# Experts on the two chosen experts of each token only, through DRAM slots, instead of all eight on every token

## The chip, the cores and the metric

The kernel runs on one core of one Trainium2 chip, in one launch, in 32-bit floats. The metric is the device time of the launch in microseconds (us). TensorE is PE in the profile, VectorE DVE, ScalarE ACT, GpSimd POOL, and SyncE (SP) issues the DMAs of the kernel before.

## The reference, cut to what matters

Four parts follow each other, each `x = x + layernorm(part(layernorm(x)))` on x of 8 x 512 x 128: a windowed attention, a two-layer local transformer, a gated recurrence, and a mixture of experts. The change touches the last two, which share one function. The recurrence, per batch row b and time t (8 rows, 512 steps):

```
h_tilde = tanh(c_t + r_t * (u * s));  s = z_t * s + (1 - z_t) * h_tilde
```

The experts (E = 8, K = 2, D = 128, H = 512), for each of the 4096 tokens x:

```
scores = softmax(x @ Wg + bg);  topk_probs, topk_idx = top_k(scores, 2)
h  = gelu(x @ W1[e] + b1[e])           # for every expert e
eo = h @ W2[e] + b2[e]
out = sum over the two chosen e of topk_probs * eo[e]
```

The reference computes all eight experts for each token and then takes two, with exact gelu. Only the two chosen are needed for the result. Which experts a token chooses is known only at run time.

## The kernel before, in words

Everything is written by hand with semaphores; each engine runs its own list of instructions strictly in order. `recurrence_and_experts` (from line 1070) is the last of three stages. It cuts time into NB = 4 blocks of P = 128 steps; a block holds 128 steps x 8 batch rows, 1024 tokens, as 8 tiles of 128.

A loop over "ticks" `s` is written out on each engine: tick `s` is step `t = s % 128` of block `i = s // 128`. In each tick ACT does the tanh of the step (`step`, line 1420), then DVE a three-element scan (line 1553) that makes the new state, and a small product for the next step (line 1555). Everything else hangs on ticks as well:

- Ticks 2 to 62 of a block prepare the next block: `p_centre`, `p_square`, `p_variance`, `p_scale`, `p_add` in four parts; ticks 66 to 104 make its transposes, projections and gates (`turn_x`, `project_*`, `copy_x`, `gate_*`, `candidate`, `tables`, `whole_z`).
- The block that has ended is worked on during the next: `turn_states` at tick 0 (line 1285), two norms up to tick 25, `turn_tokens` at 27, `logits` at 32 (line 1300), the softmax around `exps` at 38, and ten steps of `routing` at 40 to 49, the last of which (line 1657) leaves the weight of the chosen two and zero elsewhere. `turn_weights` and `biases` then start the accumulator with the weighted b2.
- From 48 ticks into that block (`DELAY`), the experts run as 16 "units" per block: a unit is one expert on four token tiles. Its `up` is 4 matmuls of 512 columns (line 1265), `gelu` 4 activations of 128 x 512 (line 1415), `down` 16 matmuls of 128 columns (line 1275), and `weigh` 4 DVE operations that add the result, times its weight, to the accumulator (line 1566). All eight experts stay in SBUF, so no DMA is part of this. A unit has 8 ticks.
- Ticks 66 to 82 of the block after that hold the last norm (`r_centre` to `r_scale`) and the last sum (`add_experts`, POOL, line 1206); SP then stores the block (line 1173).

After step 511 there are no more steps, but block 3 must still be routed, and the units of block 2 that were not done, and all of block 3, must still run.

Of the kernel before, what the change touches and what calls it, by code (L numbers as in the profile page):

```python
# [16 lines left out]
F32 = mybir.dt.float32  # L17
BF16 = mybir.dt.bfloat16
ALU = mybir.AluOpType
# [4 lines left out]
P = 128  # L24
B, T = 8, 512
# [1044 lines left out]
def recurrence_and_experts(nc, ps, X, Y, out_dram, u_in, w_in, b_in, gamma, beta,  # L1070
                           wg_in, bg_in, w1_in, b1_in, w2_in, b2_in, c_ident, c_ties):

    with ExitStack() as ctx:
# [3 lines left out]
        def sem(name):  # L1077
# [26 lines left out]
        w1, b1_rows, b1 = sb("w1", [P, E, H]), sb("b1_rows", [E * HCH, P]), sb("b1", [P, E, HCH])  # L1104
        w2, b2 = sb("w2", [P, E, HCH, P]), sb("b2", [E, P])
        ties = sb("ties", [P, 2, E, E])
        xTs, wtT = sb("xTs", [P, 2, B * P]), sb("wtT", [E, B * P])
        lgt, mx, ex, den = sb("lgt", [P, B, E]), sb("mx", [P, B]), sb("ex", [P, B, E]), sb("den", [P, B])
        ge, gt, rank = sb("ge", [P, B, E, E]), sb("gt", [P, B, E, E]), sb("rank", [P, B, E])
        wt = sb("wt", [P, 2, B, E])  # L1110
        hid, accs = sb("hid", [P, 2, HCH, 4 * P]), sb("accs", [P, 2, B, P])

        T_U, T_D, T_N = 0, 4, 6
# [18 lines left out]
        compared, masked, both, ranked, wt_sb, wtT_ps, wtT_sb, base_ps, base_sb = (  # L1132
            sem("compared"), sem("masked"), sem("both"), sem("ranked"), sem("wt_sb"), sem("wtT_ps"),
            sem("wtT_sb"), sem("base_ps"), sem("base_sb"))
        b1_ps, b1_sb = sem("b1_ps"), sem("b1_sb")
        up_ps, hid_sb, down_ps, acc_sb = sem("up_ps"), sem("hid_sb"), sem("down_ps"), sem("acc_sb")
        N_LOADS, N_LOADS_E, N_ZERO = 12, 3, 9
        GB = B // 4
        UNITS = GB * E
        SPU = P // UNITS  # L1140
        DELAY = 48
        TICKS = NB * P + DELAY + P + 3 * SPU

        def unit(s, behind):

            q = s - P - DELAY - SPU * behind
            j, m, c = q // P, q % P // SPU, q % SPU
            return (j, m, c) if 0 <= j < NB else (None, None, None)
# [7 lines left out]
        def _(sp):  # L1156
# [9 lines left out]
            sp.dma_start(b2[:, :], b2_in).then_inc(loaded, 16)  # L1166
            sp.dma_start(b1_rows[:, :], b1_in.rearrange("e (c p) -> (e c) p", p=P)).then_inc(loaded_e, 16)
            sp.dma_start(w1[:, :, :], w1_in.rearrange("e d h -> d e h")).then_inc(loaded_e, 16)
            sp.dma_start(w2[:, :, :, :], w2_in.rearrange("e (c p) d -> p e c d", p=P)).then_inc(loaded_e, 16)
            out_tiles = out_dram.rearrange("b (i p) d -> i p b d", p=P)  # L1170
            for i in range(NB):
                sp.wait_ge(done, i + 1)
                sp.dma_start(out_tiles[i], X[:, 8 * i:8 * i + 8, :]).then_inc(stored, 16)
# [3 lines left out]
        def _(pool):  # L1177
# [30 lines left out]
            for part in range(2 * GB):  # L1208
                p_rsqrt(0, part)
# [616 lines left out]
```

## Time and profile before

| | us |
|---|---|
| median of 3 runs (1799.65 to 1805.62) | 1805.54 |
| profiled execution | 1802.93 |
| its span, first to last instruction | 1801.1 |
| last stage begins (first SP, POOL instructions) | 1110.6 |
| first step of the recurrence | 1146.4 |
| last step of the recurrence | 1618.1 |
| last store issued | 1796.7 |

How to read it: the busy share of an engine is over the whole span and mixes stages with different limits. The granted clock of TensorE is given in tenths of 2.4 GHz. The trace records each 32-bit matmul as two passes, so its counts on PE are twice those of the code; a transpose is one pass.

### The profile page before, as it was taken

Reading aid. Unit: us, or ns where it says so; the run is one execution under the profiler, and the core shown is the slowest. Engines: PE = TensorE matmul, PEld = TensorE weight load, DVE = VectorE, ACT = ScalarE, POOL = GpSimd, SP = SyncE. Lnnn points to the kernel's source line nnn. Section 1 sums busy time; section 2 is a strip of 40 time slices with the busy share of each in tenths; the row PEclk is TensorE's granted clock in tenths of the full one; section 3 lists DMA queues with packets and bytes.
Section 4 is the critical chain, followed back from the end, with each engine's and each line's share of the span. In section 5 each row is a group of like instructions: output and inputs, shape, how many; then the busy total and the mean of one; then the engine's idle time right before and its main releaser. Section 6 shows DMA issues by size and latency. Waiting matters only on the chain. (4 is left out here: it accounts for less than half of the span.)

```text
span 1801.1 us, 35969 instructions
## 1 busy us (share of the span) xinstructions
PE 1498.8 (83%) x12721; PEld 1030.5 (57%) x12785; DVE 1168.4 (65%) x2828; ACT 1036.6 (58%) x2351; POOL 584.6 (32%) x607
## 2 busy tenths in 40 slices
PE   5888848999999797999999795220798999999996
PEld 3666635666666454666666453000565766777775
DVE  3776736888887465888888564568557766664212
ACT  3666627888887235878888432453464664554442
POOL 4677655445544124544544122101001010000000
PEclk9998959999999999999999998655799999999998
DMA  2000010000000000000000002100000000000000
GB/s 57 2 2 2 2 59 1 2 2 2 2 2 2 27 1 14 2 2 2 2 2 2 1 1 65 37 1 0 1 1 1 2 12 1 1 13 1 13 1 12
DMA packets 20317, 15.85 MB, mean 9 GB/s; under 512 B 5850, under 2 KB 17452, under 8 KB 20140
## 3 DMA queue, kind: packets, MB, share of 16 engines
q1 hardware_dynamic: 20140, 13.55, 2.5%
q8 instruction: 104, 1.70, 0.4%
q14 instruction: 73, 0.60, 0.1%
HBM read 11.45 MB, written 2.10 MB: 8 GB/s over the span
## 5 line engine op out<-in xcount | busy, mean ns | idle before, releaser
L609 POOL TENSOR_TENSOR lt_t_sin<-lt_raw,lt_rot 128x512 f32<-128x512 f32 x128 | 160.4, 1274 | 301.3 <-ACT lt_raw L821 289.2
L1275 PEld LDWEIGHTS ps<-re_w,re_hid 128*128 128x128 f32 x2048 | 237.9, 192 | 24.3 <-issue 21.7
L1265 PE MATMUL ps<-re_xTs,re_w 128*128 128x512 f32 x512 | 239.9, 609 | 7.1 <-ACT re_hid L1415 7.0
L1415 ACT ACTIVATE re_hid<-ps,re_b 128x512 f32<-128x512 f32 x256 | 173.0, 678 | 118.6 <-PE ps L1265 118.4
L1275 PE MATMUL ps<-re_w,re_hid 128*128 128x128 f32 x2048 | 239.5, 275 | 0.0
L1420 ACT ACTIVATE re_add<-re_link 128x8 f32<-128x8 f32 x512 | 110.1, 215 | 177.4 <-DVE re_link L1553 173.1
L1553 DVE TENSOR_TENSOR_SCAN re_link<-re_mul,re_add 128x24 f32<-128x24 f32 x512 | 105.7, 206 | 115.1 <-ACT re_add L1420 79.4
L1566 DVE SCALAR_TENSOR_TENSOR re_accs<-ps,re_wt,re_accs 128x128 f32<-128x128 f32 x256 | 83.5, 346 | 116.9 <-PE ps L1275 116.5
L1265 PEld LDWEIGHTS ps<-re_xTs,re_w 128*128 128x128 f32 x512 | 94.0, 195 | 109.6 <-issue 88.2
L618 POOL TENSOR_TENSOR lt_t_cos<-lt_t_cos,lt_t_sin 128x1024 f32<-128x1024 f32 x64 | 151.7, 2371 | 9.2
L849 ACT ACTIVATE lt_prob<-lt_prob 128x512 f32<-128x512 f32 x128 | 80.6, 630 | 101.6 <-DVE lt_prob L981 101.6
L669 PE MATMUL ps<-lt_wqkv,lt_hT 128*128 128x512 f32 x256 | 124.6, 610 | 6.1 <-ACT lt_hT L814 6.1
L978 DVE TENSOR_REDUCE lt_mx<-ps 128x4 f32<-128x512 f32 x128 | 87.9, 686 | 41.8 <-PE ps L707 41.8
L1555 DVE TENSOR_TENSOR re_add<-re_link,re_z 128x8 f32<-128x8 f32 x512 | 93.0, 182 | 17.9 <-DVE re_link L1553 0.2
L716 PE MATMUL ps<-lt_ident,lt_prob 128*128 128x128 f32 x512 | 80.8, 280 | 25.3 <-ACT lt_prob L849 25.3
L716 PEld LDWEIGHTS ps<-lt_ident,lt_prob 128*128 128x128 f32 x512 | 58.4, 141 | 73.4 <-ACT lt_prob L849 56.8
L735 PEld LDWEIGHTS ps<-lt_v_pair,lt_pT 128*64 128x64 f32 x1024 | 65.3, 138 | 49.3 <-ACT lt_pT L861 49.3
L981 DVE TENSOR_TENSOR lt_prob<-ps,lt_mx 128x512 f32<-128x512 f32 x128 | 88.5, 692 | 4.4
L787 PE MATMUL ps<-lt_fT,lt_w 128*128 128x512 f32 (+1 forms) x192 | 88.0, 608 | 1.7 <-ACT lt_fT L916 1.7
L954 DVE TENSOR_TENSOR lt_t_cos<-ps,lt_rot 128x1024 f32<-128x1024 f32 x64 | 78.0, 1219 | 9.0 <-ACT lt_raw L821 6.3
L946 DVE TENSOR_REDUCE lt_ssum<-lt_sq 128x16 f32<-128x1024 f32 x64 | 78.1, 1220 | 3.7 <-ACT lt_sq L833 3.7
L963 DVE TENSOR_TENSOR lt_t_cos<-lt_t_cos,lt_rn 128x1024 f32<-128x1024 f32 x64 | 77.8, 1216 | 2.0 <-POOL lt_t_cos L618 2.0
(238 smaller groups left out, 3245.7 us busy)
## 6 DMA issues: line engine op xcount, KB each, us to landing
re_w<-L_ffn_W_dram SPq DMA_DIRECT2D x1, 2048.0 KB, 9.0
out_dram<-X SPq DMA_DIRECT2D x4, 512.0 KB, 3.2
X<-L_attn_x_dram SPq DMA_DIRECT2D x3, 512.0 KB
lt_wqkv<-L_ffn_wqkv_dram SPq DMA_DIRECT2D x2, 768.0 KB, 4.8
lt_w<-L_ffn_w_dram SPq DMA_DIRECT2D x2, 341.0 KB
lt_rot_base<-const_rot_dram SPq DMA_DIRECT2D x1, 512.0 KB, 4.2
lt_wo<-L_ffn_wo_dram SPq DMA_DIRECT2D x2, 256.0 KB, 4.9
X<-L_attn_x_dram SPq DMA_DIRECT2D x1, 384.0 KB, 5.6
```

The source lines that it names most:

```text
L609: pool.tensor_tensor(t[:, :, :, to], u[:, :, :, frm], r[:, :, to].unsqueeze(2).to_broadcast([P, 2, LH, half]), ALU.mult)\
L618: pool.tensor_tensor(t, t, t_sin[:, :], ALU.add).then_inc(roped, 1)
L669: pe.matmul(ps[:, T_QK + i, :], hT[:, :], wqkv[:, i * INNER:(i + 1) * INNER], start=True, stop=True).then_inc(qk_ps, 1)
L716: mm = pe.transpose(ps[:, T_S + r, P * c:P * c + P], prob[:, r, c, :], ident[:, :])
L787: mm = pe.matmul(ps[0:size, bank + c % 2, :], w1[:, col:col + size], fT[:, :], start=True, stop=True)
L981: dve.tensor_tensor(prob[:, r, :, :], s, mx[:, r, :].unsqueeze(2).to_broadcast([P, LP, P]), ALU.subtract).then_inc(shifted, 1)
L1265: pe.matmul(ps[:, T_U + c, :], w1[:, m % E, P * c:P * c + P], xTs[:, j % 2, 4 * P * (m // E):4 * P * (m // E) + 4 * P], start=True, stop=T ...
L1275: mm = pe.matmul(ps[:, T_D + m % 2, P * t:P * t + P], hid[:, m % 2, c, P * t:P * t + P], w2[:, m % E, c, :], start=(c == 0), stop=(c == HC ...
L1415: act.activation(hid[:, m % 2, c, :], ps[:, T_U + c, :], ACT.Gelu, bias=b1[:, m % E, c:c + 1])\
L1420: act.activation(add[:, i % 2, t + 1, :, H_], link[:, t, :, A_], ACT.Tanh).then_inc(h_sb, 1)
L1553: dve.tensor_tensor_scan(row[0], row[1], row[2], 0.0, ALU.mult, ALU.add).then_inc(linked, 1)
L1555: dve.tensor_tensor(add[:, i % 2, t + 2, :, S_], link[:, t + 1, :, S_], z[:, i % 2, t + 1, :], ALU.mult)\
```

## The change

For each block, the 2048 (token, expert) pairs are sorted by expert into tiles of 128 slots, one expert per tile. Each expert's list is rounded up to whole tiles, and 23 tiles (`SLOTS`) hold any split. All 23 are always run.

1. Weights: w1 and w2 are no longer loaded into SBUF. At the start SP copies w1, w2, b1 and b2 into one DRAM tensor `pack_d`, 128 rows of 1156 floats per expert (592 KB). For each tile SP reads the expert's number from SBUF into a register and fetches the 592 KB into one of four ring buffers.
2. Slots: `routing` grows from 10 to 24 DVE steps (ticks 40 to 63). `count` on PE (tick 50) counts pairs with 16 matmuls; DVE waits for it at tick 51.
3. Scatter: POOL writes the 1024 token rows twice, with 16 indirect DMAs of 128 rows of 512 bytes, into `xg_d` in DRAM (from tick 60); SP reads the 23 tiles back with two DMAs (tick 90).
4. Per tile, five ticks apart from tick 112: 1 transpose (four tiles share one bank and one ACT copy), 4 `up` matmuls of 128 columns, 4 activations of 128 x 128, 4 `down` matmuls and a one-row matmul that adds b2; every fourth tile one ACT copy of 128 x 512 and one store of the results to DRAM.
5. Gather: POOL reads the results back with 16 indirect DMAs (from tick 236, that is tick 108 of the next block); DVE multiplies all 128 x 2048 by the weights and adds the two halves (tick 262). The last norm follows at ticks 262 to 280.

`turn_weights`, `biases`, `copy_weights`, `copy_biases` and the 256 small `weigh` operations go. POOL has two new memsets before its loop, of 128 x 128 and of 128 x 2944 (`xg`).

The diff, cut:

```diff
+        SLOTS = 23
+        GROUPS = (SLOTS + 3) // 4
+        RING, ROW = 4, 2 * H + HCH + P
...
+        def due(s, t):
+            j, rest = divmod(s - t - P, P)
+            return j if rest == 0 and 0 <= j < NB else None
+        def unit(s, t):
+            j, q = divmod(s - t - P - DELAY, P)       # DELAY = 112, SPU = 5
+            return (j, q // SPU) if 0 <= j < NB and q % SPU == 0 and q // SPU < SLOTS else (None, None)
...  SP
+            def fetch_slots(i):
+                sp.wait_ge(scattered, 256 * (i + 1))
+                sp.wait_ge(xgT_ps, GROUPS * i)
...
+            def fetch_expert(j, k):
+                M = SLOTS * j + k
+                sp.wait_ge(owned, j + 1)
+                expert = sp.value_load(owner[0:1, j % 2, k:k + 1], min_val=0, max_val=E - 1)
+                sp.wait_ge(down_ps, max(0, M - RING + 1))
+                sp.dma_start(ring[:, M % RING, :], pack_d[bass.ds(expert, 1), :, :].rearrange("e p r -> (e p) r"))\
+                    .then_inc(ring_sb[M % RING], 16)
...  SP's order: fetch_expert unit(s, -8), store_results unit(s, 9), fetch_slots due(s, 90), last store due(s, 284)
...  POOL
+            pool.memset(ones[:, :], 1.0).then_inc(zeroed, 1)
+            pool.memset(xg[:, :, :], 0.0).then_inc(zeroed, 1)
+            def scatter(i, n):
...
+                pool.indirect_dma_start(
+                    out=xg_d[:, :], out_offset=bass.IndirectOffsetOnAxis(ap=slots[:, i % 2, n // 2, n % 2:n % 2 + 1], axis=0),
+                    in_=yn[:, n // 2, :], in_offset=None, bounds_check=SLOTS * P - 1, oob_is_err=False)\
+                    .then_inc(scattered, 16)
+            def gather(j, n):
+                if n == 0:
+                    pool.wait_ge(res_out[j % 2], 16 * GROUPS * (j // 2 + 1))
+                    pool.wait_ge(acc_sb, j)
...
+                for n in range(2 * B):
+                    j = due(s, 60 + n)
+                    if j is not None:
+                        scatter(j, n)
+                    j = due(s, 236 + n)
+                    if j is not None:
+                        gather(j, n)
...  PE
+            def up(j, k):
+                M, G = SLOTS * j + k, GROUPS * j + k // 4
+                pe.wait_ge(xgT_sb, G + 1)
+                pe.wait_ge(ring_sb[M % RING], 16 * (M // RING + 1))
+                pe.wait_ge(hid_sb, max(0, M - 1))
...  PE's order: turn_slots unit(s, -8) every fourth, up unit(s, 0), down unit(s, 6), count at t == 50
+            def count(i):
+                pe.wait_ge(selected, i + 1)
...
+                for t in range(B):
+                    pe.matmul(ps[:, at, 0:E], ones[:, :], sel[:, t, :], start=(t == 0), stop=(t == B - 1))
+                pe.matmul(ps[:, at, B * E:2 * B * E], earlier[:, :], rows, start=True, stop=False)
+                for t in range(1, B):
+                    mm = pe.matmul(ps[:, at, B * E + E * t:2 * B * E], ones[:, :], rows[:, 0:B * E - E * t],
+                                   start=False, stop=(t == B - 1))
+                mm.then_inc(counted, 1)
...  ACT's order: copy_slots unit(s, -4) every fourth, gelu c at unit(s, 1 + c), copy_results unit(s, 9) every
...  fourth, r_square due(s, 268)
...  DVE's order: weigh and r_centre due(s, 262), r_variance due(s, 272), r_scale due(s, 278)
+            def weigh(j):
+                dve.wait_ge(back_sb, 256 * (j + 1))
...
```

## Rows read from the trace of the kernel before

**Rows 1.** The page: busy time by engine, and the granted clock in 40 slices
```profile
PE 1498.8 (83%) x12721; PEld 1030.5 (57%) x12785; DVE 1168.4 (65%) x2828; ACT 1036.6 (58%) x2351; POOL 584.6 (32%) x607
PEclk9998959999999999999999998655799999999998
```
**Rows 2.** Busy time by stretch: length, PE, PEld, DVE, ACT, POOL, granted clock, DMA
```profile
1146.40:1229.10 82.70, 15.14 (x23) 5.01 (x24) 60.78 (x281) 36.90 (x141) 6.80 (x10) 0.54 0.00 1
1280.00:1361.00 81.00, 78.72 (x405) 54.87 (x404) 41.08 (x196) 45.41 (x126) 3.09 (x4) 0.93 0.00 1
1497.00:1618.30 121.30, 116.23 (x673) 83.56 (x672) 84.45 (x344) 66.91 (x201) 7.88 (x7) 1.00 0.02 5
1618.30:1796.60 178.30, 166.55 (x989) 123.72 (x987) 52.50 (x129) 69.33 (x100) 12.04 (x10) 0.97 0.01 4
```
**Rows 3.** The page's costliest groups: busy, mean ns, then idle before them
```profile
L1265 PE MATMUL ps<-re_xTs,re_w 128*128 128x512 f32 x512 | 239.9, 609 | 7.1 <-ACT re_hid L1415 7.0
L1275 PE MATMUL ps<-re_w,re_hid 128*128 128x128 f32 x2048 | 239.5, 275 | 0.0
L1420 ACT ACTIVATE re_add<-re_link 128x8 f32<-128x8 f32 x512 | 110.1, 215 | 177.4 <-DVE re_link L1553 173.1
```
**Rows 4.** Timeline of ACT: the first tanh, two of block 0, the first of block 1
```profile
1146.37 0.22 ACT L1420 ACTIVATE re_add<-re_link 128x8 f32<-128x8 f32 x1 [0.58 <-DVE re_link L1545]
...
1186.36 0.22 ACT L1420 ACTIVATE re_add<-re_link 128x8 f32<-128x8 f32 x1 [0.70 <-DVE re_link L1553]
1186.88 0.22 ACT L1420 ACTIVATE re_add<-re_link 128x8 f32<-128x8 f32 x1 [0.30 <-DVE re_link L1553]
...
1229.09 0.22 ACT L1420 ACTIVATE re_add<-re_link 128x8 f32<-128x8 f32 x1 [0.89 <-DVE re_link L1545]
```
**Rows 5.** Timeline of DVE, tick 49 of block 1: the last step of routing
```profile
1278.47 0.22 DVE L1657 SCALAR_TENSOR_TENSOR re_wt<-re_rank,re_wt 128x64 f32<-128x64 f32 x1
```
**Rows 6.** Timeline of PE: the 16 passes of `logits`, in block 1 and after the recurrence
```profile
1260.98 3.58 PE L1300 MATMUL ps<-re_wg,re_xTs 128*128 128x8 f32 x16 [1.41 <-ACT re_xTs L1425]
...
1653.60 1.85 PE L1300 MATMUL ps<-re_wg,re_xTs 128*128 128x8 f32 x16
```
**Rows 7.** ACT: an extra copy between two tanh of block 1, and a 128x128 copy
```profile
1259.65 0.22 ACT L1420 ACTIVATE re_add<-re_link 128x8 f32<-128x8 f32 x1 [0.30 <-DVE re_link L1553]
1259.77 0.57 ACT L1425 COPY re_xTs<-ps 128x512 f32<-128x512 f32 x1
1260.23 0.22 ACT L1420 ACTIVATE re_add<-re_link 128x8 f32<-128x8 f32 x1
...
L814 ACT COPY lt_hT<-ps 128x128 f32<-128x128 f32 x64 | 17.3, 271 | 7.6 <-PE ps L658 7.5
```
**Rows 8.** POOL: a memset and the operation behind it; line 1201 (min/median/max ns)
```profile
1110.67 2.87 POOL L1180 MEMSET re_mul<- 128x2080 f32 x1
...
1113.88 0.20 POOL L1191 TENSOR_TENSOR re_p_rs<-re_p_var,re_eps 128x4 f32<-128x4 f32 x1
...
L1201 POOL TENSOR_SCALAR re_z<-re_z x8: 620/980/988, 1137.5 to 1473.1; 128x512 f32<-128x512 f32 x8
```
**Rows 9.** The page's DMA issues: size and median us from issue to landing
```profile
lt_rot_base<-const_rot_dram SPq DMA_DIRECT2D x1, 512.0 KB, 4.2
lt_ident<-const_ident_dram SPq DMA_DIRECT2D x1, 64.0 KB, 1.7
```
**Rows 10.** Timeline after the recurrence: block 3's states turned, its routing ended
```profile
1623.82 1.04 PE L1285 MATMUL ps<-re_ident,re_link 128*128 128x128 f32 x8
...
1666.43 0.22 DVE L1657 SCALAR_TENSOR_TENSOR re_wt<-re_rank,re_wt 128x64 f32<-128x64 f32 x1
```
**Rows 11.** Timeline of the end: the last norm, the last sum, the store
```profile
1786.05 1.22 DVE L1496 TENSOR_REDUCE re_r_total<-re_accs 128x8 f32<-128x1024 f32 x1
...
1794.29 2.34 POOL L1206 TENSOR_TENSOR X<-X,re_r_cen 128x1024 f32<-128x1024 f32 x1 [1.42 <-DVE re_r_cen L1503]
1796.66 0.37 SPq L1173 DMA_DIRECT2D out_dram<-X  x1
```

More of the change, by code:

```diff
@@ L17 @@
 F32 = mybir.dt.float32
+I32, U32 = mybir.dt.int32, mybir.dt.uint32
 BF16 = mybir.dt.bfloat16
@@ new lines, in recurrence_and_experts @@
+        choice = steps[:, 0:2 * E].rearrange("p (k e) -> p k e", e=E)
+        full = steps[:, 2 * E:2 * E + E * E].rearrange("p (e j) -> p e j", j=E)
+        order = steps[:, 2 * E + E * E:2 * E + E * E + SLOTS * (E - 1)].rearrange("p (n e) -> p n e", e=E - 1)
+        sel, mask, mslot = sb("sel", [P, B, E]), sb("mask", [P, B, 2, E]), sb("mslot", [P, B, 2, E])
+        over, tiles, upto, start = sb("over", [P, E, E]), sb("tiles", [P, E]), sb("upto", [P, E]), sb("start", [P, E])
+        place, passed = sb("place", [P, B, E]), sb("passed", [P, SLOTS, E - 1])
@@ new lines, in down @@
+            def down(j, k):
+                M, G = SLOTS * j + k, GROUPS * j + k // 4
+                out = ps[:, T_D + G % 2, P * (k % 4):P * (k % 4) + P]
+                pe.wait_ge(hid_sb, M + 1)
+                pe.wait_ge(res_sb, max(0, G - 1))
+                for c in range(HCH):
+                    pe.matmul(out, hid[:, M % 3, c, :], ring[:, M % RING, H + P * c:H + P * c + P],
+                              start=(c == 0), stop=False)
+                pe.matmul(out, ones[0:1, :], ring[0:1, M % RING, 2 * H + HCH:ROW], start=False, stop=True)\
+                    .then_inc(down_ps, 1)
@@ L1327, in _ @@
                 i, t = s // P, s % P
[L1328 to L1333 removed]
+                j, k = unit(s, -8)
+                if k is not None and k % 4 == 0:
+                    turn_slots(j, k)
+                j, k = unit(s, 0)
+                if k is not None:
+                    up(j, k)
+                j, k = unit(s, 6)
+                if k is not None:
+                    down(j, k)
                 if 1 <= i <= NB:
@@ new lines, in routing @@
+                if part == 11:
+                    dve.wait_ge(counted, i + 1)
+                    dve.tensor_tensor(over[:, :, :], ps[:, T_N + 1, 0:E].unsqueeze(2).to_broadcast([P, E, E]), full,
+                                      ALU.is_gt).then_inc(overs, 1)
+                if part == 12:
+                    dve.wait_ge(overs, i + 1)
+                    dve.tensor_reduce(tiles[:, :], over[:, :, :], AX, ALU.add).then_inc(tiled, 1)
+                if part == 13:
+                    dve.wait_ge(tiled, i + 1)
+                    dve.tensor_tensor_scan(upto[:, :], ones[:, 0:E], tiles[:, :], 0.0, ALU.mult, ALU.add)\
+                        .then_inc(upto_in, 1)
@@ L1679, in _ @@
                     step(i, t)
-                j, m, c = unit(s, 2)
-                if c is not None and c % 2:
-                    weigh(j, m, c // 2)
                 if i + 1 < NB and t < 64:
```

340 lines of the change are left out of this document (210 added, 130 removed).

## The prediction

> **What bounds the kernel now.** I read the page's busy line first: PE is busy 83% of the span, but that is a mean over three stages [rows 1]. So I read the busy time by stretch in the last stage. In block 0 of the recurrence PE is busy 15 of 83 us and its clock is low (0.54): there the chain tanh, scan, tanh sets the pace. From the first expert unit on, PE is busy 95 to 97% at a clock near 1, and so it stays until the last unit [rows 2]. The groups say with what: the two expert matmuls are 239.9 + 239.5 us [rows 3]. They work on all eight experts, so what the change removes lies on the path wherever PE is the bound, that is from 1280 to 1786. It is not worth its own 479 us, for the recurrence waits under it: two quiet steps start 0.52 us apart [rows 4], 128 of them are 66 us, and a block with its side work cannot be shorter than about 83. The question is what blocks 1 to 3 fall to, and what the time after the last step becomes. The profiled execution took 1802.9 us, 1.8 over its span and 0.15% under the median of 1805.5; I sum against it and end on the median.
>
> **PE's new work.** A pass of 128 columns is 239.5/2048 = 0.117 us [rows 3]. A tile has 9 matmuls, two passes each, and a transpose: 19 passes, 2.2 us. 92 tiles are 204 us instead of 479. 44% of the slots are padding (2944 for 2048 pairs), which the sum contains.
>
> **The start: +4.1 us.** POOL's memsets stand ahead of its first norm step, which starts right behind them at 1113.88, and this norm is the head of the serial chain to the first step. 2080 columns took 2.87 us [rows 8], so 2944 take 4.06. Nothing hides it. The copies into DRAM and the extra loads on SP come behind the loads that the recurrence needs, and the first fetch, in tick 104 of block 1, is some 200 us later: nothing.
>
> **The recurrence: 471.9 us become 414.** Block 0 stays: 1229.1 - 1146.4 = 82.7 [rows 4].
> Block 1, to tick 49, has almost no expert work in the kernel before either, so it can be read: 1278.5 - 1229.1 = 49.4 [rows 4, 5]. Then the new count: 16 matmuls, 32 passes. The 16 passes of the logits took 3.58 us in this very stretch [rows 6], so 7.2; DVE reaches its wait two ticks after the chosen pairs are marked, so it stands for 5.6, and the scan, the bound here, is queued behind that wait. Nine more ticks 6.6 with the last preparation; ticks 60 to 127 as in block 0, 1229.1 - 1186.4 = 42.7 [rows 4]; the other new small DVE steps mostly fit into the slack of a step, 1.5. Sum 106.
> Block 2 carries block 0's tiles. ACT gets 4 activations per tile. A 128x512 copy of 0.57 between two tanh stretched the step to 0.58, and a 128x128 copy is 0.27 [rows 7]: with four of five ticks taking one such activation, the step hides it; with a gate, or a group's copy in the same tick, it doesn't. I count 12 copies at 0.4 and ten gates at 0.3: 8 us. The count runs at the fast clock (1.85 for 16 passes [rows 6]): -3.5, but one tile is ahead of it in PE's order: +2. Late tiles 3. Sum 116.
> Block 3 has nothing to prepare: 66 for the steps, 16 for the states and routing (49.4 less 49 quiet steps and 8 of preparation), count 4, the ACT work 8, late tiles 3, and on DVE the final weighting and norm of block 0: about 2.4 + 1.2 + four passes of 1.22 [rows 11], 8.5. Its first instruction waits for the gathers: 3 (below). Sum 109.
> 82.7 + 106 + 116 + 109 = 414: -58.
>
> **The unknown c: one indirect DMA on POOL.** No such thing is in the trace. From below it is bounded by what SP spends to issue a plain one, 0.37, from above by a 128x1024 POOL operation, 2.34 [rows 11]. I take 1.2: POOL has to read 128 offsets and make 128 addresses, which SP's plain DMA is spared, and where it only adds 4 columns it takes 0.2 [rows 8]: 1.2 lies near the middle, as neither end is the nearer row. In the blocks, tick 58, where the slots are known, to tick 108, where ACT copies the first slots, is 33 us by the times above; less a landing (2.5) and the fetch of the slots (4.4), 16 scatters have 26: hidden up to c = 1.6. The 16 gathers have about 18 us from tick 108 to DVE's wait: 16 x 1.2 + 2 = 21, the 3 us above.
>
> POOL can also be held up by DVE. Line 1201 took 0.62 at the least, which is how long the two before the first step took, and 0.98 in the median, beside DVE's steps [rows 8]: a factor of 1.6, which I keep for a rival. The Trainium skill, "SBUF — State Buffer", section "A bandwidth-pool intuition that's wrong (but worth ruling out)", speaks against the change here: GpSimd cannot write the descriptors of its DMAs while VectorE holds the port that they share, and one that takes 620 ns alone took about 3100 beside a VectorE copy. The row agrees in direction, not in size; at 3100 ns in the blocks alone the sum would be near 1866. Its section "Who interferes with whom" names two-port copies and tensor_scalar as the ones that do this, and a tensor_tensor only against POOL's reads; the scan and the sum of every step would then cost little.
>
> **After the last step: 182.8 us become 195.5.** Here the strings are in series.
> (a) States turned to chosen pairs: 1666.6 - 1623.8 = 42.8 before [rows 10], of which about 12 are waits behind expert units of 7 us; 31 remain. Turn 1, count 3.7 and ten small steps 3; the weighting and norm of block 1, now in front on DVE, 5; tiles of block 2 in between on PE and ACT 4; gathers of block 1 late by 5. Sum 53.
> (b) 16 scatters and a landing: 19.2 + 2.5 = 21.7. Block 2's last 9 tiles run beside it.
> (c) Slots fetched (4.4, near the 512 KB of rows 9), transposed, copied: 6.3. First up at 81.
> (d) Tiles. 592 KB land in about 4.65 by the line through 64 and 512 KB [rows 9]. A ring buffer's round is issue 0.4, landing 4.65, its up and the next 1.9, down 1.05, semaphores 0.4: 8.4, over four buffers 2.1; a store in front in SP's order adds a quarter of 1.0. PE alone 2.2. I take T = 2.4. But ACT's order puts the last square of block 2 behind tile 5 of block 3, and it needs block 2's gathers: those start when its last store has landed, about 27 after (a), end 21 later, weighting and centring 6, so 56 after (a), where tile 5 is done 43 after it: 13 us of standing. Then 17 tiles x 2.4 + 2. Last tile 99 after (a).
> (e) Copy and store 3.6, gathers 21.4, weighting and norm 14 (the old chain to the last sum was 1796.6 - 1786.0 = 10.6 [rows 11], plus the weighting), store and end 4.5: 142.5 after (a).
> 53 + 142.5 = 195.5: +12.7. So this part gets longer although a block's tiles take 55 us where its units took 112: four strings of 16 DMAs, their landings and waits take the gain back.
>
> Sum: 4.1 - 58.2 + 12.7 = -41. 1802.9 - 41 = 1762, on the median 1764.
>
> **Rivals.**
> *Slower, by c alone.* The path after the last step holds four strings of 16, block 3 one: 80 us per us of c. From c = 1.7 the gain is gone; at 2.0 the first tiles of three blocks are late too (19): 1764 + 64 + 19 = 1847. For it: 128 scattered addresses to a DMA, and POOL's time of 2.34 for one pass over 1024 columns [rows 11]. Against: POOL's operations on a few columns, the nearest in size of what is handled, cost 0.2 [rows 8].
> *Slower, by the tiles' pace.* If reading the register, issue and landing make T = 4, the 26 tiles on the path cost 42 more and the quiet parts of blocks 2 and 3 (3.1 us per five ticks) 16: 1822. It decides from T = 3.9. For it: 54 MB move where 4 did, and SP does all fetches in order. Against: 592 KB per 4 us is 148 GB/s, and 512 KB landed in 4.2 with nothing in flight beside it.
> *DVE holds POOL up.* 1.6 times c in the blocks only (after the last step DVE is 29% busy [rows 2]): first tiles late by 5 in three blocks, gathers by 11: 1790.
> *Faster.* c = 0.6: the two gather waits go, 8, and three strings shrink by 9.6 each: 1727.
>
> **Chances.** Forecast 0.38 (1735 to 1796), DVE holding POOL 0.07, small c 0.15: faster 0.60. Between the forecast and the slower rivals lies no change, 0.12 (within 0.5%, what this measurement can tell from none). c above 1.7 0.19, pace 0.09: slower 0.28. Range 1720 to 1840; the bounds of c alone, 0.37 and 2.34, would span 1716 to 1891, and I leave out the outermost of both ends.
>
> **What would show it.** c is the distance of two indirect DMAs on POOL. The first step should move to 1150.5, the last to about 1564. Line 1285 of block 2 should start near 1340. DVE should wait for PE at the count for some 5 us in block 1. ACT should stand about 13 us in front of its last square of block 2. Wrong would be: steps of blocks 2 and 3 that wait for fetches, PE still over 80% busy after the last step, or a last stage that ends after 1801.

## The result: 0.66% faster, and where the forecast gain went

The changed kernel took 1794.68 us (median of 16 runs, 1782.03 to 1799.32), the kernel before 1804.86 (16 runs, 1799.65 to 1809.93): a ratio of 0.9934, 95% interval 0.9915 to 0.9953. The sign was right and the size was not: 10 us less against 41 forecast. The profiled execution of the changed kernel took 1798.8 us, its span 1796.6; 4 us of what follows is this one execution's distance from the median.

Its page, against [rows 1] and [rows 3]: the expert matmuls fell from 479 us to 253 (and 51 for the new one-row matmul of b2). PE's busy share fell only from 83 to 76%, since the clock fell too: a pass of these matmuls took 0.18 us on the mean, where the prediction counted 0.117.

```profile
PE 1364.7 (76%) x12005; PEld 985.2 (55%) x12005; DVE 1123.9 (63%) x2636; ACT 1007.2 (56%) x2503; POOL 714.7 (40%) x737
PEclk9998869999999899999999898655566857878695
L1391 PE MATMUL ps<-re_ring,re_hid 128*128 128x128 f32 x736 | 125.1, 325 | 53.3 <-ACT re_hid L1541 53.2
L1381 PE MATMUL ps<-re_xgT,re_ring 128*128 128x128 f32 x736 | 128.2, 330 | 28.8 <-issue 17.7
L1302 POOL DMA_INDIRECT re_back<-re_res_hbm,re_slots x64 | 64.1, 1001 | 90.9 <-DMA re_res_hbm<-re_res 71.1
L1293 POOL DMA_INDIRECT re_xg_hbm<-re_yn,re_slots x64 | 62.9, 983 | 87.2 <-DVE re_slots L1818 68.9
```

The stretches that answer to [rows 2] (same columns: length, five engines, clock, DMA share, GB/s): blocks 1 to 3, then the time after the last step in four pieces.

```profile
1234.00:1340.00 106.00, 39.24 (x151) 27.92 (x150) 76.35 (x318) 46.37 (x162) 26.30 (x30) 0.54 0.17 55
1340.00:1460.00 120.00, 100.37 (x515) 86.99 (x514) 76.32 (x317) 71.25 (x252) 38.28 (x43) 0.71 0.50 154
1460.00:1573.00 113.00, 88.03 (x506) 78.26 (x506) 73.73 (x297) 61.77 (x239) 35.96 (x36) 0.75 0.54 169
1573.00:1632.00 59.00, 42.30 (x246) 38.10 (x246) 27.13 (x31) 21.94 (x58) 16.25 (x15) 0.71 0.44 137
1632.00:1680.00 48.00, 39.30 (x252) 35.53 (x252) 2.96 (x13) 17.14 (x55) 23.31 (x24) 0.82 0.71 231
1680.00:1750.00 70.00, 53.65 (x381) 47.67 (x380) 8.40 (x6) 29.46 (x91) 12.64 (x12) 0.88 0.60 190
1750.00:1796.00 46.00, 0.77 (x6) 0.46 (x4) 8.41 (x6) 1.53 (x2) 20.25 (x19) 0.55 0.14 39
```

The last scan ends at 1573; before, it was 1618 [rows 2]. So the recurrence ends 45 us earlier and is itself 50 us shorter (58 were forecast), and the time from its last scan to the end grew from 183.0 to 223.8 us. In none of the four pieces of that time is an engine busy for more than 82%; these are means, and PE is closer to the limit in the last tiles (e1). The first and last scan and the waits from 1500 on (waiting tile and line, releaser, total, times, longest) show why:

```profile
1151.79 0.21 DVE L1682 TENSOR_TENSOR_SCAN re_link<-re_mul,re_add 128x24 f32<-128x24 f32 x1 [0.40 <-ACT re_add L1556]
...
1572.82 0.21 DVE L1682 TENSOR_TENSOR_SCAN re_link<-re_mul,re_add 128x24 f32<-128x24 f32 x1
```
```profile
DVE re_back L1691 <- DMA re_back<-re_res_hbm,re_slots: 135.6, 3, 72.4
POOL re_back L1302 <- DMA re_res_hbm<-re_res: 69.3, 3, 46.3
...
ACT re_accs L1500 <- DVE re_r_cen L1627: 57.0, 3, 32.6
PEld ps L1391 <- ACT re_hid L1541: 33.1, 8, 13.4
...
DVE re_over L1788 <- PE ps L1429: 16.9, 2, 9.7
```

DVE waits for gathers (line 1691), ACT's last square waits for DVE (1500), PE waits for ACT (1391), and DVE waits for the count on PE (1788). The four places, in order of time, are these; the number in brackets is how long the engine stood.

```profile
1586.35 2.29 DVE L1691 TENSOR_TENSOR re_back<-re_back,re_wsel 128x2048 f32<-128x2048 f32 x1 [8.46 <-DMA re_back<-re_res_hbm,re_slots]
...
1635.58 0.22 DVE L1788 TENSOR_TENSOR re_over<-ps,re_steps 128x64 f32<-128x64 f32 x1 [9.68 <-PE ps L1429]
...
1637.40 0.17 DVE L1818 CAST re_slots<-re_slot_f 128x16 uint32<-128x16 f32 x1
```
```profile
1699.73 1.06 ACT L1500 ACTIVATE re_accs<-re_r_cen 128x1024 f32<-128x1024 f32 x1 [13.27 <-DVE re_r_cen L1627]
```
```profile
1754.14 1.07 POOL L1302 DMA_INDIRECT re_back<-re_res_hbm,re_slots  x1 [46.30 <-DMA re_res_hbm<-re_res]
1756.99 1.01 POOL L1302 DMA_INDIRECT re_back<-re_res_hbm,re_slots  x1 [1.78 <-issue]
...
1775.23 1.00 POOL L1302 DMA_INDIRECT re_back<-re_res_hbm,re_slots  x1 [0.30 <-issue]
```

### The profile page after: what moved, and what is told of

Its sections match the earlier page's. It is cut to its first block and busy times, and to the rows that moved or that the text cites. A ratio compares the mean times of both kernels' runs of the same rounds, so it can differ in the third digit from the quotient of the medians.

```text
span 1796.6 us, 35172 instructions
## 1 busy us (share of the span) xinstructions
PE 1364.7 (76%) x12005; PEld 985.2 (55%) x12005; DVE 1123.9 (63%) x2636; ACT 1007.2 (56%) x2503; POOL 714.7 (40%) x737
## 5 line engine op out<-in xcount | busy, mean ns | idle before, releaser
L1682 DVE TENSOR_TENSOR_SCAN re_link<-re_mul,re_add 128x24 f32<-128x24 f32 x512 | 105.6, 206 | 96.7 <-ACT re_add L1556 55.3
L1391 PE MATMUL ps<-re_ring,re_hid 128*128 128x128 f32 x736 | 125.1, 325 | 53.3 <-ACT re_hid L1541 53.2
L1541 ACT ACTIVATE re_hid<-ps,re_ring 128x128 f32<-128x128 f32 x368 | 119.0, 362 | 74.6 <-PE ps L1381 74.6
L1381 PE MATMUL ps<-re_xgT,re_ring 128*128 128x128 f32 x736 | 128.2, 330 | 28.8 <-issue 17.7
L1391 PEld LDWEIGHTS ps<-re_ring,re_hid 128*128 128x128 f32 x736 | 113.9, 236 | 59.5 <-ACT re_hid L1541 58.7
L1381 PEld LDWEIGHTS ps<-re_xgT,re_ring 128*128 128x128 f32 x736 | 113.0, 234 | 40.9 <-issue 23.3
L1302 POOL DMA_INDIRECT re_back<-re_res_hbm,re_slots x64 | 64.1, 1001 | 90.9 <-DMA re_res_hbm<-re_res 71.1
L1293 POOL DMA_INDIRECT re_xg_hbm<-re_yn,re_slots x64 | 62.9, 983 | 87.2 <-DVE re_slots L1818 68.9
L1691 DVE TENSOR_TENSOR re_back<-re_back,re_wsel 128x2048 f32<-128x2048 f32 x4 | 9.2, 2291 | 135.6 <-DMA re_back<-re_res_hbm,re_slots 135.6
```

What stands on the lines that cost most here:

```text
L1302: pool.indirect_dma_start(out=back[:, n // 2, n % 2, :], out_offset=None, in_=res_d[j % 2][:, :], in_offset=bass.IndirectOffsetOnAxis(ap=s ...
L1381: mm = pe.matmul(ps[:, T_U + M % 2, P * c:P * c + P], ring[:, M % RING, P * c:P * c + P], xgT[:, G % 2, P * (k % 4):P * (k % 4) + P], star ...
L1391: pe.matmul(out, hid[:, M % 3, c, :], ring[:, M % RING, H + P * c:H + P * c + P], start=(c == 0), stop=False)
L1541: op = act.activation(hid[:, M % 3, c, :], ps[:, T_U + M % 2, P * c:P * c + P], ACT.Gelu, bias=ring[:, M % RING, 2 * H + c:2 * H + c + 1])
L1682: dve.tensor_tensor_scan(row[0], row[1], row[2], 0.0, ALU.mult, ALU.add).then_inc(linked, 1)
```

## The experiments

The theory: after the last step the time is set by strings of 16 indirect DMAs and by the order in which each engine's list holds its waits. Rival 1: the 54 MB of weight fetches set the pace. Rival 2: TensorE's lower clock does. All runs are of the changed kernel with the edit shown. In the table a ratio is against the kernel before on the same chip; "us" is the ratio less 0.9934, times 1805; the last three columns are from each run's profile: first to last scan, last scan to the slots of block 3, last scan to the end of the span.

| run | ratio (95%) | us | steps | to slots | to end |
|---|---|---|---|---|---|
| changed kernel | 0.9934 (0.9915 to 0.9953) | | 421.0 | 64.6 | 223.8 |
| e1 thin fetch | 0.9892 (0.9836 to 0.9949) | -8 | 411.8 | 60.3 | 217.3 |
| e2 half the gathers | 0.9793 (0.9760 to 0.9826) | -25 | 415.5 | 53.0 | 201.7 |
| e3 half the scatters | 0.9938 (0.9909 to 0.9967) | +1 | 412.6 | 59.0 | 222.6 |
| e4 norm of block 2 late | 0.9857 (0.9824 to 0.9891) | -14 | 416.9 | 65.2 | 211.0 |
| e5 norm of block 1 late | 0.9867 (0.9833 to 0.9901) | -12 | 417.9 | 49.8 | 213.7 |
| e6 fetch before store | 0.9930 (0.9899 to 0.9961) | -1 | 411.5 | 62.7 | 221.7 |
| e7 count waited for later | 0.9959 (0.9926 to 0.9991) | +5 | 421.5 | 63.8 | 227.2 |
| e8 half the rows gathered | 0.9963 (0.9937 to 0.9989) | +5 | 413.4 | 58.9 | 223.9 |
| e9 fillers on PE | 0.9907 (0.9871 to 0.9944) | -5 | 413.2 | 58.0 | 215.6 |
| e10 short count | 0.9829 (0.9799 to 0.9858) | -19 | 402.2 | 63.9 | 226.1 |
| e11 both norms late | 0.9804 (0.9764 to 0.9845) | -23 | 416.0 | 49.9 | 193.9 |
| e12 together | 0.9623 (0.9595 to 0.9652) | -56 | 398.1 | 51.4 | 184.4 |
| e13 and gathers of block 1 late | 0.9589 (0.9556 to 0.9622) | -62 | 398.9 | 45.5 | 179.2 |
| e14 and fillers | 0.9580 (0.9551 to 0.9610) | -64 | 399.3 | 47.2 | 180.7 |

The spread of one program has to be known before small differences are read: the profiles of e4, e5, e9, e11 and the changed kernel have the same code up to the last step and took 413.2 to 421.0 for the steps, with the changed kernel's own the longest. The intervals are 3 to 10 us wide on either side, so a difference of a few us in the run times shows nothing by itself.

**e1, thin fetch.**
```diff
-                sp.dma_start(ring[:, M % RING, :], pack_d[...][:, :, :] ...
+                cols = slice(0, ROW) if M < RING else slice(2 * H, 2 * H + HCH)
+                sp.dma_start(ring[:, M % RING, cols], pack_d[...][:, :, cols] ...
```


> Leaves out: from the fifth tile on, the weights are not fetched; only their 4 bias columns are (2 KB instead of 592), in the same place of the same queue and behind the same waits, so the tiles use the four weight sets of the first tiles. Theory (the time after the last step is set by strings of indirect DMAs and by the order of waits on each engine, fetches cost only where SP holds them behind a store or behind the fetch of the slots): the tiles of block 3 fall from 2.9 to about 2.6 us, the first of them starts 3 us earlier, in all 8 to 18 us less than the changed kernel (1777 to 1787). Rival 1 (the 54 MB of weights set the pace of the tiles and delay everything beside them): the tiles fall to the 2.2 to 2.4 of PE alone in block 3, and blocks 2 and 3 of the recurrence get 8 each shorter, 30 or more in all (below 1765). Rival 2 (TensorE's low clock makes its own work dearer and that is the bound): within 5 us of the changed kernel.

Measured: 8 less, with intervals that overlap the changed kernel's. Twelve tiles of block 3, from the second to the fifth of ACT's copies of results, took 33.8 us in the changed kernel and 29.8 here, 2.82 and 2.48 per tile (these stretches, changed kernel and e1, in the columns of [rows 2]):

```profile
1710.68:1744.52 33.84, 30.65 (x228) 27.00 (x229) 0.00 (x0) 17.14 (x55) 0.00 (x0) 1.00 0.79 255
```
```profile
1705.10:1734.90 29.80, 29.80 (x228) 26.90 (x228) 0.00 (x0) 17.08 (x54) 0.00 (x0) 1.00 0.19 46
```

So nearly all the weight bytes together are worth 0.34 us per tile against the changed kernel's profile; with the same fetches the twelve tiles took 32.7 to 38.1 us in the other runs. Rival 1 asked for 30 us and falls. The rows show one thing more: without the bytes PE is busy from end to end, at a granted clock of 1.00. These 2.48 us are PE's own price of a tile, which the prediction put at 2.2.

**e2, half the gathers** (one memset of zeros added in block 0).
```diff
-                    if j is not None:
+                    if j is not None and n < B:
                         gather(j, n)
```
and 128 for 256 where `back_sb` is waited for.


> Leaves out: 8 of each block's 16 gathers (the rows that are not gathered are zeros from one memset in block 0). Theory (strings and order): 8 x 1.30 = 10.4 us off the last string, about 8 off DVE's wait for block 1's gathers in front of block 3's norms (8.46 in the trace), and about 10 of the 13.3 that ACT stands in front of block 2's last square: 25 to 29 less in all, 1766 to 1770. Rivals 1 and 2 (fetch traffic or the clock set the time): the stands would only move to the next wait, so the last string alone counts: 10 less, about 1784.

Measured: 25 less, as the theory had it. ACT's two stands in front of the last squares of blocks 1 and 2 all but went:

```profile
1573.82 1.06 ACT L1503 ACTIVATE re_accs<-re_r_cen 128x1024 f32<-128x1024 f32 x1 [2.63 <-DVE re_r_cen L1630]
1669.32 1.06 ACT L1503 ACTIVATE re_accs<-re_r_cen 128x1024 f32<-128x1024 f32 x1 [3.55 <-DVE re_r_cen L1630]
```

**e3, half the scatters.**
```diff
-                    if j is not None:
+                    if j is not None and n < B:
                         scatter(j, n)
```
and 128 for 256 where `scattered` is waited for.


> Leaves out: 8 of each block's 16 scatters (the second half of the token tiles; their slots stay zero). The prediction's sum counted the 16 scatters of block 3 in series with the rest, which gives 8 x 1.28 = 10 less. Theory (strings and order): the scatters do end 10 us earlier, but then PE's last tiles of block 2 hold the first tile (6 to 7 earlier instead of 10), and ACT still stands in front of block 2's last square until that block's own gathers have landed, which no scatter delays. So the stand grows by what the start gains, and the time is 0 to 4 less than the changed kernel (1790 to 1795). Rival 1 (fetch traffic): as good as nothing too, but with no longer stand: the first tile itself would not move. Rival 2 (clock): 10 less, the string is no PE work.

Measured: nothing (+1). The string was 10 us shorter, the slots were copied 27.6 us after they were known instead of 30.3, and the stand was there as before, at 13.12:

```profile
1675.90 1.06 ACT L1500 ACTIVATE re_accs<-re_r_cen 128x1024 f32<-128x1024 f32 x1 [13.12 <-DVE re_r_cen L1627]
```

The time came as expected, the way did not: counted from the slots, the first tiles moved by 3 us, not 6 to 7, and the stand did not grow. The last scatter was issued at 1625.95, yet SP's fetch of the slots went out only at 1635.84: it stands in SP's order behind a store and the fetches of block 2's late tiles. So here the scatters were no longer the last thing in front of the tiles.

**e4, norm of block 2 late.** `r_square`, `r_variance`, POOL's `rsqrt`, `r_scale`, `add_experts` and SP's store of block 2 stand 40 ticks later:
```diff
-                j = due(s, 268)
+                j = due(s, 268, {2: 40})      # and so 272, 274, 278, 280, LAST - 1
```


> Full computation; only the last norm of block 2 (ACT's square to POOL's sum) stands 40 ticks, 8 tiles, later in the engines' orders, behind tile 13 of block 3 instead of tile 5. Theory: ACT's stand of 13.3 us goes and nothing takes its place; the last tile, the gathers and the end come 10 to 13 us earlier: 1782 to 1785. Rival 1 (the fetches set the pace): the stand had let the ring fill, so the tiles after it slow down, 0 to 5 less. Rival 2 (clock): 10 to 13 less too, as the stand is not PE work; it is not told apart here from the theory except by the tile pace, which would rise when the clock falls.

Measured: 14 less. The square no longer stands:

```profile
1705.17 1.06 ACT L1502 ACTIVATE re_accs<-re_r_cen 128x1024 f32<-128x1024 f32 x1
```

**e5, norm of block 1 late.**
```diff
-                j = due(s, 262)
+                j = due(s, 262, {1: 56})      # weighting; the norm {1: 64}, its store {1: 100}
```


> Full computation; the weighting and last norm of block 1 stand behind the routing of block 3 in the engines' orders instead of in front of its first variance. Theory: DVE no longer stands 8.46 us for the gathers, the 6 us of weighting and centring leave the path, ACT's square does not stand in front of the tiles, so the tiles are less bunched and the count less late; the slots of block 3 are known 14 to 20 us earlier and the end comes 12 to 18 earlier: 1777 to 1783. Rival 1 (fetch pace): the tiles of block 2 stay as late as they are, the count waits behind them as before (9.7), and what is gained in front is lost there: 0 to 6 less. Rival 2 (clock): the norms gain 14, the count does not: about 8 less.

Measured: 12 less. The slots were known 49.8 us after the last step instead of 64.6; DVE's wait for the count fell from 9.68 to 5.52. Five of the 15 were lost again, but not in ACT's stand for block 2's gathers. That was still 12.76, and it ended 14.6 us earlier too, 112.3 us after the last step instead of 126.9. They were lost behind it, from the end of the stand to the copy of the last tile (changed kernel, then e5):

```profile
1699.73:1750.81 51.08, 46.49 (x323) 41.12 (x323) 2.44 (x2) 25.23 (x78) 4.23 (x3) 0.93 0.61 194
```
```profile
1679.24:1734.77 55.53, 50.01 (x323) 44.56 (x323) 2.45 (x2) 25.23 (x79) 4.22 (x3) 0.86 0.57 178
```

PE was busy 3.5 us longer for the same passes, at a clock of 0.86 instead of 0.93. In both runs the clock was low right behind the stand (0.66 and 0.63 in the first 11 us), in which PE had been busy for 1.5 us; here it took longer to rise. So rival 2 does have a share in this part, of a few us.

**e6, fetch before store.**
```diff
-                j, k = unit(s, -8)
+                j, k = unit(s, -12)           # SP: fetch_expert
```


> Full computation; in SP's order each weight fetch stands 12 ticks ahead of its tile instead of 8, which puts the fetch of tile k+4 in front of the store of the group that ends with tile k, and the first fetch of block 3 in front of block 2's last store. Theory: every fourth tile after the last step gets 1.0 to 1.5 us shorter (2.9 to 2.6 on the mean over 17 tiles: 4 to 5), the 3 us at the first tile of block 3 are lost again in ACT's stand, which hangs on the gathers, and in the blocks 0 to 4: 4 to 9 less (1786 to 1791). Rival 1 (bytes set the pace): no change, the bytes are the same. Rival 2 (clock): no change.

Measured: no difference that can be told (0.9930), less than expected. The profiles show a part of it: the twelve tiles took 32.2 us here against 33.8, and 30.8 to 31.8 in e12 to e14, which have this edit among others, against 32.7 in e11.

**e7, count waited for later.**
```diff
-                    if 40 <= t < 40 + ROUTING:
-                        routing(i - 1, t - 40)
+                    for part in range(ROUTING):
+                        if t == 40 + part + (7 if part > 10 and i < NB else 0):
+                            routing(i - 1, part)
```


> Full computation; in blocks 1 to 3 DVE's wait for the count and the 12 routing steps behind it stand 7 ticks later in DVE's order, so that the scan goes on while PE counts. Theory: DVE's 17.9 us of waiting for the count (three waits, the longest 7.2) go but for some 2; the recurrence gets 13 to 16 shorter, and the time after the last step stays: 1779 to 1783. Rival 1 (fetches): the tiles are tied to ticks, so in shorter blocks more of them are late, and half comes back: 1786 to 1790. Rival 2 (clock): as the theory. A further rival: the slots come 4 us later, so the first slots are late at tick 108: 5 of it lost per block.

Measured: nothing gained. DVE's wait for the count went (17.9 us to none), but DVE's wait for the tanh grew from 55.3 to 76.4. The trace of block 3 shows a way that none of the expectations had, PE first and then ACT:

```profile
1516.18 3.58 PE L1426 MATMUL ps<-re_sel,re_ones 128*128 128x8 f32 x16
1519.61 0.67 PE L1427 MATMUL ps<-re_sel,re_earlier 128*128 128x64 f32 x2
1520.07 3.10 PE L1429 MATMUL ps<-re_sel,re_ones 128*128 128x56 f32 x14
1523.02 2.05 PE L1381 MATMUL ps<-re_xgT,re_ring 128*128 128x128 f32 x8
```
```profile
1525.12 0.37 ACT L1541 ACTIVATE re_hid<-ps,re_ring 128x128 f32<-128x128 f32 x1 [7.49 <-PE ps L1381]
1525.38 0.20 ACT L1556 ACTIVATE re_add<-re_link 128x8 f32<-128x8 f32 x1
```

The count holds PE for 7 us at the low clock, a tile's first matmuls stand behind it, ACT's gelu stands for them 7.49 us, and the tanh of the next step stands behind the gelu. The wait had not been removed, it had changed its engine.

**e10, short count**, which takes away the work instead of the wait.
```diff
-                for t in range(B):
-                    pe.matmul(ps[:, at, 0:E], ones[:, :], sel[:, t, :], start=(t == 0), stop=(t == B - 1))
...
+                pe.matmul(ps[:, at, 0:B * E].rearrange("p (e t) -> p e t", t=B), ones[:, :],
+                          sel[:, :, :].rearrange("p t e -> p e t"), start=True, stop=True)
+                pe.matmul(ps[:, at, B * E:2 * B * E], earlier[:, :], rows, start=True, stop=True).then_inc(counted, 1)
```
and on DVE a scan over the eight tiles of each expert and two sums.


> Full computation; the count of the pairs is 2 matmuls of 64 columns instead of 16 of 8 to 64, and the running sum over the 8 token tiles is one more scan and two more small sums on DVE (0.7 us per block). Theory (the count stands in front of the tiles in PE's order at the low clock, 7.3 us in a block, and either DVE or, by way of the tiles' matmuls, ACT and so the tanh waits for it, which is why moving DVE's wait gained nothing): the recurrence gets 4 to 5 shorter in each of blocks 1 to 3, and the slots of block 3 come 4 earlier: 14 to 20 less in all (1775 to 1781). Rival (the tiles that stand ahead of the count in PE's order are what is waited for): DVE's wait only falls from 17.9 to 10 or more, 5 less in all.

Measured: 19 less, in the profile all of it in the steps (402.2; the others without this edit 411 to 422). The count of block 3's stretch:

```profile
1508.56 0.48 PE L1430 MATMUL ps<-re_sel,re_ones 128*128 128x64 f32 x2
1508.87 0.36 PE L1432 MATMUL ps<-re_sel,re_earlier 128*128 128x64 f32 x2
```

The 4 us expected after the last step did not show: 63.9 to the slots, where DVE stood 10.2 us for block 1's gathers instead of 8.46: the gathers did not come as much earlier as the steps did.

**e8, half the rows gathered**: what an indirect DMA costs.
```diff
-                    out=back[:, n // 2, n % 2, :], ... ap=slots[:, j % 2, ...
+                    out=back[0:64, n // 2, n % 2, :], ... ap=slots[0:64, j % 2, ...
```


> Leaves out: the gathers of the token rows of partitions 64 to 127 (they stay zero); still 16 indirect DMAs per block, each of 64 rows instead of 128. The prediction gave an indirect DMA its price by its 128 addresses. If the price goes by rows: POOL's pitch falls from 1.30 to 0.7 to 0.8, and the time falls as with half as many DMAs, 20 to 25 less (1770 to 1775). If it goes by the instruction: the pitch stays at 1.2 to 1.3 and the time within 5 of the changed kernel (1790 to 1799). In both the landing after the last one may get shorter by under 1.

Measured: it goes by the instruction. 64 rows took 0.94 us and a pitch of 1.24, 128 rows 1.00 and 1.30:

```profile
1759.73 0.94 POOL L1303 DMA_INDIRECT re_back<-re_res_hbm,re_slots  x1 [0.30 <-issue]
1760.97 0.94 POOL L1303 DMA_INDIRECT re_back<-re_res_hbm,re_slots  x1 [0.30 <-issue]
```

**e9, fillers on PE.**
```diff
+                if i == NB and t in (5, 10, 15, 20, 25):
+                    pe.wait_ge(centred, 2 * NB - 1)
+                    for n in range(10):
+                        pe.matmul(ps[:, T_N, 0:P], ident[:, :], ident[:, :], start=True, stop=True)
```


> Adds 50 matmuls of 128 columns on the identity (result unused) on PE at five places between the states of block 3 and its turned tokens, where PE waits for ACT and DVE. Theory: the granted clock there rises from 0.71; the count (5.2 us at the low level) and the logits (2.41) get 2 to 3 shorter in all, and the fillers (12 us at the high level) cost little as PE stood: between 3 less and 3 more. Rival 2 (the low clock after the last step is what makes this part long): the passes of the tiles fall from 1.9 to 1.06 us and the end comes 10 or more earlier. Rival 1: no change.

Measured: 5 less, with intervals that overlap the changed kernel's; its profile was 8 shorter after the last step. The clock did rise, from 0.68 to 0.91 in the same stretch (changed kernel, then e9), but the 58.0 us to the slots lie less than 1 us below the spread of the kernels with the same order and without fillers (58.9 to 65.2), so this run does not tell the clock from the spread.

```profile
1573.00:1610.00 37.00, 20.68 (x112) 18.07 (x111) 21.55 (x17) 11.25 (x31) 16.25 (x15) 0.68 0.37 118
```
```profile
1573.00:1610.00 37.00, 30.48 (x222) 28.19 (x221) 21.38 (x15) 12.04 (x32) 14.06 (x13) 0.91 0.40 116
```

**e11, both norms late**: the edits of e4 and e5, with both blocks' stores behind the last weight fetch.
```diff
+                j = due(s, 262, {1: 56})           # weighting
+                j = due(s, 268, {1: 64, 2: 40})    # the norms
+                i = due(s, LAST - 1, {1: 193, 2: 67})
```


> Full computation; both moves at once: the weighting and norm of block 1 behind the routing of block 3, the last norm of block 2 eight tiles later; the stores of both blocks stand behind the last weight fetch. Theory: the 14 us that the first move brought up to the slots are no longer given back in ACT's stand, so the gains add up and a little more: last step to end 223.8 less 12.8, 10.2 and 4 to 5 is 196 to 198; 1764 to 1768 in time. Rival (fetches): with the stand gone the tiles run at the ring's pace and the gains don't add up: 1774 to 1779.

Measured: 23 less (1769.4 us, just above the range), with 193.9 us after the last step where 196 to 198 was expected. The gains add up and a little more, 29.9 us after the last step against 12.8 and 10.1 alone, and the twelve tiles ran at a clock of 1.00.

**e12, together**: e11, e10, e6, the memset of `xg` behind the first step, and block 3's last weighting, norm, sum and store in two halves, the first beside the second eight gathers.
```diff
+                    .then_inc(back_h[n // B] if j == NB - 1 else back_sb, 16)
...
+                    half_in(0); half_var(0); half_in(1); half_out(0); half_var(1); half_out(1)
```


> Full computation; both moves, the short count, the fetches 12 ticks ahead, the memset of 2944 columns behind the first step, and the last weighting, norm and store in two halves, the first beside the second eight gathers. Theory: both moves 29, the count 14 to 20, the memset 2.6, the halves 5 to 6, the fetches 2 to 4 where no stand takes them: 1734 to 1745. Rival (fetches set the pace once the waits are gone): tiles at 2.9 instead of 2.5 in block 3, and late tiles in the shorter blocks: 1750 to 1760.

Measured: 1733.27 us against 1804.78 on the same chip. Its trace named one more order, DVE, POOL and PE in the first 20 us after the last step:

```profile
1561.29 1.22 DVE L1656 SCALAR_TENSOR_TENSOR re_yn<-re_cen,re_rs 128x1024 f32<-128x1024 f32 x1 [7.02 <-POOL re_rs L1283]
```
```profile
1567.69 2.07 PE L1414 MATMUL ps<-re_ring,re_hid 128*128 128x128 f32 x8 [8.14 <-ACT re_hid L1560]
```

POOL had issued block 1's last gather at 1558.27 and only then came to the inverse root of block 3's norm.

**e13, gathers of block 1 late.**
```diff
-                    j = due(s, 236 + n)
+                    j = due(s, 236 + n, {1: 44})
```


> Full computation; the kernel with all moves together, and block 1's gathers behind block 3's two norms in POOL's order instead of in front. In the kernel without this, the inverse root of block 3's first norm stands 7.02 us behind these gathers, and PE's tile matmuls wait 8.14 for ACT, which waits for that norm. Theory (order of waits): both go, the gathers still land before block 1's weighting, and the slots of block 3 come 6 to 9 earlier: 1724 to 1728. Rival 2 (the low clock in this stretch, 0.77, is the price): the passes stay as long and the slots come only 0 to 4 earlier: 1729 to 1734.

Measured: 1730.84 us, 0.9589 (0.9556 to 0.9622). The theory's time was missed and rival 2's range met, though the intervals of e12 and e13 overlap, so the time alone decides nothing. In the profile it went the theory's way: the slots came 5.9 us earlier after the last step, just short of 6, and DVE's wait for the root was 2.06:

```profile
1564.55 1.23 DVE L1656 SCALAR_TENSOR_TENSOR re_yn<-re_cen,re_rs 128x1024 f32<-128x1024 f32 x1 [2.06 <-POOL re_rs L1283]
```

**e14, and fillers**: e13 with e9's edit.


> As the kernel with block 1's gathers late, plus the 50 filler matmuls on PE between the states and the turned tokens of block 3. Theory: with no wait of 8 us left for PE the clock is near its high level anyway, the fillers' 12 us stand in front of tiles that are not on the path: 0 to 4 more than without them. Rival 2: 5 to 8 less, as the filler run showed in its profile (215.6 after the last step against 222 to 227 in kernels with the same order there).

Measured: 0.9580, not to be told from e13, with the clock at 1.00 instead of 0.88 in the same stretch (e13, then e14). That is the theory's answer; rival 2 wanted 5 to 8. It settles only this stretch, and only from 0.88 upward; the clock behind the stand (e5) was not tested by an edit.

```profile
1551.00:1580.00 29.00, 24.41 (x166) 21.93 (x165) 14.31 (x27) 14.34 (x47) 8.74 (x8) 0.88 0.54 164
```
```profile
1551.00:1580.00 29.00, 27.23 (x217) 25.07 (x216) 15.54 (x33) 13.76 (x45) 6.73 (x6) 1.00 0.46 136
```

## Why the prediction was right on the blocks and wrong on the end

*The start* (forecast +4.1): the memset cost 2.64, the distance from the stage's first memset to the first norm step (5.92 against 3.28 before). It took 2.56 us where [rows 8] scaled by columns gave 4.06. The rest of the 5.1 by which the first step moved is the stage's later begin in this execution (1112.96 against 1110.60).

*The recurrence* (forecast 414): 421.0 in the profiled execution, 413 to 421 in the five with the same code. Blocks 1 to 3 took 106, 122 and 109 against 106, 116 and 109; block 2 was 114 to 119 in the other four. The term holds as a sum. The count in it was under-priced: DVE waited 4.83, 5.92 and 7.19 us where 5.6 and twice some 4 were counted, as the fast clock was assumed from block 2 on and its first 16 passes took 3.58 us in every block. And the prediction read the count as DVE's wait alone. It was PE's time in front of the tiles (e7, e10).

*c* (forecast 1.2): 1.30 for a gather, 1.28 for a scatter. The size was right and the reason was not: 64 addresses more cost 0.06, the rest is the instruction (e8). The rivals that hung on c and on the tiles' pace (decided from 3.9, measured 2.8) are out.

*DVE holding POOL up*: no. All 64 scatters of the changed kernel lie between 0.967 and 1.252 us, the 48 beside the steps among them. The Trainium skill, "SBUF — State Buffer", section "A bandwidth-pool intuition that's wrong (but worth ruling out)", tells of a fivefold stretch of such a DMA beside a VectorE copy. Beside the small scans and sums of the steps no indirect DMA here shows one. Beside large DVE operations some do, about twofold: 1.82 to 1.88 us for a scatter beside the 128x2048 product of the weighting (e5, e11 to e14) and 2.06 for a gather beside a 128x1024 scale (e13):

```profile
1573.92 1.23 DVE L1656 SCALAR_TENSOR_TENSOR re_yn<-re_cen,re_rs 128x1024 f32<-128x1024 f32 x1 [2.03 <-POOL re_rs L1283]
1574.06 2.06 POOL L1313 DMA_INDIRECT re_back<-re_res_hbm,re_slots  x1 [0.17 <-issue]
```

*After the last step: this is the step that failed*, "182.8 us become 195.5". It became 223.8. By its own parts:

| part | forecast | measured | |
|---|---|---|---|
| (a) last step to slots | 53 | 64.6 | +11.6 |
| (b), (c) slots to the first up | 28 | 33.6 | +5.6 |
| (d) first up to the last tile | 71 | 79.8 | +8.8 |
| (e) last tile to the end | 43.5 | 45.8 | +2.3 |

(a) was mis-sized most. Block 1's late gathers and its weighting in front of block 3's norms were priced at 10 and were worth 14.8 in the profile of e5, 9 to 15 with the spread of (a); 3.1 us of it are two operations that were stretched beside each other, POOL's root (2.58 for 1.64) and DVE's scale (3.36 for 1.23). That 16 gathers on POOL's list also stand in front of the root of block 3's norm was not asked; in the changed kernel this is hidden, as DVE waits for the same gathers, and it cost 5.9 us only once that wait was moved (e12, e13).

In (b) and (c) the slots' fetch went out 24.1 us after the slots (21.7 forecast) and the first `up` 9.4 later (6.3).

In (d) the stand came as forecast, 13.27 us, though it began and ended 6 us later after the slots than forecast; that its length fits is in part luck. The excess lies behind it: 51.1 us to the copy of the last tile, where 42.8 (17 x 2.4 + 2) was forecast. PE was busy in 46.5 of these (rows at e5). So the mis-sized term is first "PE alone 2.2": a tile costs PE 2.48 at a clock of 1.00 (e1), which makes 42.2 for 17 tiles; the other 4.3 are, by this estimate, the price of the low clock behind the stand. In the remaining 4.6 PE stood. That goes with the order of SP's fetches and stores, where the prediction counted issues and bytes: twelve tiles took 33.8 us and 30.8 in e12, where the fetches stand in front.

The mechanism named, "four strings of 16 DMAs, their landings and waits", was right, but the sum over it was not a sum. Taking half of one string away gained nothing (e3), half of the three others 25 (e2): the scatters are hidden behind a stand that another string sets. Waits on in-order engines do not add: the last one decides, and one removed may uncover the next, as in e7, where the tanh then waited for PE, and in e10, where DVE's stand for the gathers grew.

What stays open: (a) was 59 to 65 us in the profiles whose order there is the same; what sets a run's place in that spread was not looked for. What the low clock behind the stand costs was not tested by an edit of its own, and 2.7 us between ACT's copy of the first slots and the first `up` have no releaser in the trace.

## What to carry to other kernels

Before a wait or a string of DMAs is priced, list for each engine what stands behind it in program order, and who waits for that; POOL's and SP's lists count as much as PE's. A gain in front of a stand can be lost in it, so find the stands first, and remove them together. Take the price of an engine's work from a stretch in which it is busy without a gap, at the clock that it is granted there. When moving a wait to a later place gains nothing, look for the same wait on another engine and take away the work that causes it: here 16 small matmuls became 2, and together with the moves of order above the change went from 0.66% to 4.1% faster (0.9589, 0.9556 to 0.9622).

## What the runs showed of the hardware

- An indirect DMA holds POOL 0.94 us for 64 rows and 1.00 for 128, and 0.30 pass before the next. Beside DVE operations of 128x512 to 128x2048 single ones took 1.46 to 2.06 (e13).
- DVE's 128x1024 scale took 3.36 us beside POOL's 128x1024 sum of 2.35 and 1.23 without it; POOL's root of 8 columns took 2.58 beside DVE and 1.64 to 1.67 without.
- Right behind a stand of 13.27 us, in which PE was busy for 1.5, the granted clock was 0.66 in the next 11 us, so mostly at the lower of its two levels (0.62 to 0.67 in e3, e5, e9 and e10), and 1.00 in the twelve tiles after that (0.91 in e3, e5 and e10).
- A memset of 2944 adjacent columns took 2.56 us, one of 2080 strided ones 2.88.
- The last stage began between 1105.5 and 1119.8 us in profiles whose first two stages are the same code. That is wider than most single effects looked for here, so profiles were compared from the first or the last step on.
